# Column sums of the adjacency matrix read from its transposed blocks, and the layer norms of the first two graphs rearranged

**Trace summary.** How to read it: one execution, slowest core, us unless ns; L and a number is a source line. 1 busy time by engine, 2 the same in 40 slices (tenths; PEclk the granted TensorE clock), 3 DMA queues, 4 the chain that set the end, 5 groups by cost and what they waited for, 6 DMA issues and landing times.

```text
span 295.2 us, 3964 instructions; the slowest of 8 cores (292.6 to 295.2 us)
## 1 busy us (share of the span) xinstructions
PE 278.2 (94%) x1362; PEld 224.4 (76%) x1362; DVE 202.5 (69%) x529; ACT 168.4 (57%) x332; POOL 142.4 (48%) x166
## 2 busy tenths in 40 slices
PE   6699998999998799999999989889999999999996
PEld 6688886888873345688878676677889898888896
DVE  1588889899589978774656498975758857514412
ACT  2476997779855999267338545455836125423430
POOL 1438759978823467924988989900006401000000
PEclk9999999999999999999999999999999999999999
DMA  6998000000140000000030000003000000000002
GB/s 105 332 340 299 7 0 3 0 1 0 51 200 1 0 0 1 2 0 0 2 129 13 0 3 0 0 3 124 1 2 0 0 2 0 0 2 0 0 0 73
DMA packets 4196, 12.54 MB, mean 42 GB/s; under 512 B 592, under 2 KB 2000, under 8 KB 3280
## 3 DMA queue, kind: packets, MB, share of 16 engines
q1 hardware_dynamic: 4032, 12.26, 12.7%
q10 hardware_dynamic: 144, 0.02, 0.1%
HBM read 11.76 MB, written 0.52 MB: 42 GB/s over the span
## 4 chain that ended last, share of the span: by engine, by line
PE 74%; DVE 15%; ACT 5%; issue 3%; DMA 2%; POOL 1%; POOLq 0%; DVEq 0%; ACTq 0%
PE bank L56 18%; PE bank L58 17%; PE bank L57 17%; PE bank L958 6%; PE bank L1340 3%; PE bank L1934 2%; PE bank L485 2%; DMA H<-adj_dram 2%; DVE HN_lo L1474 1%; DVE p_diag L1089 1%; DVE WqT_lo L1763 1%; DVE lstm_cell L1437 1%; DVE bank L1435 1%; ACT lstm_gate_g L1383 1%; PE bank L1298 1%
## 5 line engine op out<-in xcount | busy, mean ns | idle before, releaser
L56 PE MATMUL bank<-AhT_hi,HN_hi 128*128 128x512 f32 x64 | 25.3, 396 | 1.5 <-POOL HN_lo L399 1.1
L579 ACT ACTIVATE XN<-x_rest,shift,rstd 128x128 f32<-128x128 f32 x56 | 23.1, 487 | 5.7 <-DVE shift L664 5.7
L57 PE MATMUL bank<-AhT_lo,HN_hi 128*128 128x512 f32 x64 | 24.9, 390 | 0.0
L1024 ACT ACTIVATE Y<-H,bn_shift,bn_scale 128x512 f32<-128x512 f32 x32 | 23.6, 806 | 2.3 <-PE bank L958 1.2
L58 PE MATMUL bank<-AhT_hi,HN_lo 128*128 128x512 f32 x64 | 24.9, 390 | 0.0
L958 PE MATMUL bank<-Y,W2T 128*128 128x512 f32 x48 | 21.8, 596 | 1.1 <-ACT Y L1024 1.1
L1383 ACT ACTIVATE bank<-bank,lstm_bias 128x256 f32<-128x256 f32 (+2 forms) x28 | 15.0, 537 | 12.7 <-PE bank L1340 9.6
L610 ACT ACTIVATE H<-bank,vec 128x512 f32<-128x512 f32 x32 | 21.1, 684 | 0.8 <-PE bank L58 0.3
L399 POOL TENSOR_TENSOR HN_lo<-XN,HN_hi 128x512 fp32r<-128x512 f32 (+1 forms) x14 | 17.8, 1268 | 6.7 <-DVE HN_hi L718 6.7
L711 DVE BATCH_NORM_STATS2 st<-H 128x6 f32<-128x512 f32 x30 | 18.8, 679 | 0.2
L958 PEld LDWEIGHTS bank<-Y,W2T 128*128 128x128 f32 x48 | 8.9, 190 | 11.6 <-issue 7.2
(11 more groups left out here) (351 smaller groups left out, 883.3 us busy)
## 6 DMA issues: line engine op xcount, KB each, us to landing
x_rest<-x_dram SPq DMA_DIRECT2D x3, 1024.0 KB, 12.8
H<-adj_dram SPq DMA_DIRECT2D x4, 256.0 KB, 8.1
AT_raw<-adjT_dram SPq DMA_DIRECT2D x1, 1024.0 KB, 17.6
P_raw<-adj_dram SPq DMA_DIRECT2D x1, 1024.0 KB, 19.9
WihT<-L_WihT_dram SPq DMA_DIRECT2D x1, 1024.0 KB, 5.5
WqT_raw<-adjT_dram SPq DMA_DIRECT2D x1, 1024.0 KB, 5.4
WhhT<-L_WhhT_dram SPq DMA_DIRECT2D x1, 768.0 KB, 7.0
X<-x_dram SPq DMA_DIRECT2D x2, 256.0 KB, 7.0
```

The costliest lines, as they stand in the source:

```text
L56: nc.tensor.matmul(out, w[0], m[0], start=first, stop=False)
L57: nc.tensor.matmul(out, w[0], m[1], start=False, stop=False)
L579: last = nc.scalar.activation(XN[s][:, t], xin(2 * q + s)[:, t], ACT.Relu, bias=shift[:, s, t:t + 1], scale=rstd[:, s, t:t + 1])
L1024: nc.scalar.activation(Y1[b % 4][:, h], H1[:, h, b], ACT.Relu, bias=bn_shift[:, h:h + 1], scale=bn_scale[:, h:h + 1]).then_inc(s_y, 1)
```

**Old kernel.**

| | us |
|---|---|
| median of 3 runs (lowest, highest) | 297.98 (297.12, 298.36) |
| the profiled execution's own time | 297.02 |
| span of its slowest core | 295.2 |
| TensorE busy in the span | 278.2 (94%) |
| VectorE, ScalarE, GpSimd busy | 202.5, 168.4, 142.4 |
| row sum of the second `adj` tile starts (its load has landed) | 9.73 |
| layer norm of graph 0 applied on ScalarE, from, to | 11.59, 13.24 |
| first aggregation starts on TensorE | 20.17 |
| granted TensorE clock from 9 to 150 us | 1.00 |

**Task.**

```python
h = jnp.maximum(_layernorm(x, axis=-1), 0.0)
# first layer:
A_norm = A + jnp.eye(n, dtype=A.dtype)
deg = jnp.sum(A_norm, axis=0) + jnp.sum(A_norm, axis=1) - jnp.diagonal(A_norm)
dinv = jax.lax.rsqrt(deg)
A_hat = A_norm * dinv[:, None] * dinv[None, :]
agg = jnp.einsum('nm,bmd->bnd', A_hat, features)
x = agg.reshape(-1, d)
h = jax.nn.relu(_batchnorm(x @ W1.T + b1, g1, be1))
...
```

**Change tried.** The column sums no longer come from matmuls with a tile of ones. TensorE transposes the 16 blocks of the unscaled `adj` (without its diagonal), and the free-axis sums of the four PSUM banks are taken two on VectorE and two on ScalarE. ScalarE also takes the row sum of the last `adj` tile. Graph 0's layer norm moves ahead of the row sums on VectorE; both parts of its features are made by GpSimd alone. Graph 1's layer norm moves behind the scaling of the rows, among the splits of the transposed matrix; the first half of its features is split by VectorE and the second half by GpSimd.

```diff
 # GpSimd
+            pool.wait_ge(s_xn[0], 1)
+            nc.gpsimd.tensor_copy(HN[0][0][:], XN[0][:]).then_inc(s_hn[0], 1)
+            pool.wait_ge(s_hn[0], 1)
+            nc.gpsimd.tensor_tensor(HN[0][1][:], XN[0][:], as_f32(HN[0][0][:]), ALU.subtract).then_inc(s_hn[0], 1)
             half = slice(0, NT // 2)
-            pool.wait_ge(s_xn[0], 1)
-            nc.gpsimd.tensor_copy(HN[0][0][:, half], XN[0][:, half]).then_inc(s_half, 1)
-            pool.wait_ge(s_half, 1)
-            nc.gpsimd.tensor_tensor(HN[0][1][:, half], XN[0][:, half], as_f32(HN[0][0][:, half]), ALU.subtract).then_inc(s_half, 1)
-            pool.wait_ge(s_hn[1], 1)
-            nc.gpsimd.tensor_tensor(HN[1][1][:], XN[1][:], as_f32(HN[1][0][:]), ALU.subtract).then_inc(s_hn[1], 1)
+            late = slice(NT // 2, NT)
+            pool.wait_ge(s_xn[1], 1)
+            nc.gpsimd.tensor_copy(HN[1][0][:, late], XN[1][:, late]).then_inc(s_deg, 1)
+            pool.wait_ge(s_deg, 3)
+            nc.gpsimd.tensor_tensor(HN[1][1][:, late], XN[1][:, late], as_f32(HN[1][0][:, late]), ALU.subtract).then_inc(s_deg, 1)
 # TensorE
-                    last = nc.tensor.matmul(bank[u][:, 0:P], rows_t, ones[:], start=(t == 0), stop=(t == NT - 1))
+                    last = nc.tensor.transpose(bank[u][:, t * P:(t + 1) * P], rows_t, ident[:])
                     if t == NT - 1:
-                        last.then_inc(s_col, 1)
+                        last.then_inc(s_AhT, 1)
             keep_running(WARM[1])
...
+                if (s, q) == (1, 0):
+                    for m in range(NT):
+                        if m == NT // 2:
+                            pe.wait_ge(s_deg, 4)
+                        last = products(bank[s][:], (HN[s][0][:, m], HN[s][1][:, m]), (AhT[0][:, m], AhT[1][:, m]), m == 0, m == NT - 1)
+                    last.then_inc(s_agg, 1)
 # ScalarE
             ln_std(0)
             ln_apply(0, 0)
-            ln_std(1)
-            ln_apply(1, 0)
+            act.wait_ge(s_A[NT - 1], 16)
+            nc.scalar.activation(XN[1][:].rearrange("p t f -> p (t f)"), As[:, NT - 1], ACT.Copy,
+                                 accum_out=rowsum[:, NT - 1:NT]).then_inc(s_sig, 1)
+            for k, u in enumerate(COLUMNS_BY_ACT):
+                act.wait_ge(s_AhT, u + 1)
+                act.wait_ge(s_sig, k + 2)
+                nc.scalar.activation(XN[1][:].rearrange("p t f -> p (t f)"), bank[u][:], ACT.Copy,
+                                     accum_out=colsum[:, u:u + 1]).then_inc(s_sig, 1)
+            act.wait_ge(s_deg, 1)
+            nc.scalar.activation(dstd[:], deg[:], ACT.Sqrt).then_inc(s_sig, 1)
+            act.wait_ge(s_deg, 2)
+            for t in range(SCALED_BY_DVE, NT):
+                act.wait_ge(s_loop, t + 1)
+                nc.scalar.activation(As[:, t], As[:, t], ACT.Identity, scale=dinv[:, t:t + 1]).then_inc(s_rows, 1)
...
             for u in range(NT):
                 AhT_hi(u)
+                if u == 1:
+                    ln_std(1)
+            ln_apply(1, 0)
 # VectorE
             row_sum(0)
             stats_of(0, 0).then_inc(s_mv, 1)
-            row_sum(1)
             aggregated(0)
-            row_sum(2)
             ln_rstd(0)
-            row_sum(3)
-            stats_of(0, 1).then_inc(s_mv, 1)
-            aggregated(1)
...
+            for t in range(1, NT - 1):
+                row_sum(t)
+            for u in COLUMNS_BY_DVE:
+                dve.wait_ge(s_AhT, u + 1)
+                nc.vector.tensor_reduce(colsum[:, u:u + 1], bank[u][:], AX.X, ALU.add).then_inc(s_col, 1)
...
+            nc.vector.scalar_tensor_tensor(out=deg[:], in0=rowsum[:], scalar=1.0, in1=colsum[:], op0=ALU.add, op1=ALU.add).then_inc(s_deg, 1)
...                                        # dinv, three of the four row scalings as before
-            nc.vector.tensor_tensor(HN[0][1][:, half], XN[0][:, half], as_f32(HN[0][0][:, half]), ALU.subtract).then_inc(s_hn[0], 1)
-            stats_of(1, 0)
-            dve.wait_ge(s_xn[1], 1)
-            nc.vector.tensor_copy(HN[1][0][:], XN[1][:]).then_inc(s_hn[1], 1)
+            stats_of(0, 1).then_inc(s_mv, 1)
+            aggregated(1)
             for u in range(NT):
...                                        # AhT_lo(u) as before
+                if u == 1:
+                    ln_rstd(1)
+            stats_of(1, 0)
+            first = slice(0, NT // 2)
+            dve.wait_ge(s_sig, 4 + len(COLUMNS_BY_ACT))
+            nc.vector.tensor_copy(HN[1][0][:, first], XN[1][:, first]).then_inc(s_hn[1], 1)
+            dve.wait_ge(s_hn[1], 1)
+            nc.vector.tensor_tensor(HN[1][1][:, first], XN[1][:, first], as_f32(HN[1][0][:, first]), ALU.subtract).then_inc(s_hn[1], 1)
```

More of the change, by code:

```diff
@@ L191, in graph_stack_kernel @@
         deg = L0.take("deg", [P, NT])
+        colsum = L0.take("colsum", [P, NT])
         dstd = L0.take("dstd", [P, NT])
@@ L271, in graph_stack_kernel @@
         s_lw = sem("lstm_weights_loaded")
-        s_sig = sem("alpha_sigmoid_then_degree_root_ready")
+        s_sig = sem("alpha_sigmoid_then_sums_degree_root_and_graph_half_ready_on_scalar")
         s_P = sem("diffusion_matrix_parts_ready")
@@ L279, in graph_stack_kernel @@
         s_col = sem("column_sums_ready")
-        s_deg = sem("degree_then_inverse_root_ready")
+        s_deg = sem("degree_then_inverse_root_then_second_graph_late_parts_ready")
         s_rows = sem("rows_scaled")
-        s_AhT = sem("scaled_adj_transposed")
+        s_AhT = sem("adj_then_scaled_adj_transposed")
         s_Ahhi = sem("AhT_hi_ready")
@@ L294, in graph_stack_kernel @@
         s_half = sem("graph_half_ready")
+        COLUMNS_BY_DVE = (0, 2)
+        COLUMNS_BY_ACT = (1, 3)
         s_agg = sem("l0_aggregated")
@@ L368, in self_loops @@
                 pool.wait_ge(s_off, t + 1)
-                pool.wait_ge(s_row, t + 1)
+                if t < NT - 1:
+                    pool.wait_ge(s_row, t + 1)
+                else:
+                    pool.wait_ge(s_sig, 2)
                 nc.gpsimd.tensor_tensor(diagonal_block(t), diagonal_block(t), ident[:], ALU.add).then_inc(s_loop, 1)
@@ L478, in _ @@
                 nc.tensor.matmul(bank[7][:, 0:P], ones[:], ones[:], start=True, stop=True)
+            pe.wait_ge(s_const, 4)
             for t in range(NT):
@@ L483, in _ @@
                     rows_t = A_offdiag[:, t] if u == t else As[:, t, u * P:(u + 1) * P]
-                    last = nc.tensor.matmul(bank[u][:, 0:P], rows_t, ones[:], start=(t == 0), stop=(t == NT - 1))
+                    last = nc.tensor.transpose(bank[u][:, t * P:(t + 1) * P], rows_t, ident[:])
                     if t == NT - 1:
-                        last.then_inc(s_col, 1)
-            pe.wait_ge(s_const, 4)
+                        last.then_inc(s_AhT, 1)
             keep_running(WARM[1])
-            pe.wait_ge(s_deg, NT)
+            pe.wait_ge(s_deg, 2)
             pe.wait_ge(s_rows, NT)
@@ L499, in agg @@
                 if (s, q) == (0, 1):
-                    pe.wait_ge(s_half, 3)
-                aggregate(bank[s][:], HN[s], AhT).then_inc(s_agg, 1)
+                    pe.wait_ge(s_half, 1)
+                if (s, q) == (1, 0):
[4 more added lines that the diff above has]
+                    last.then_inc(s_agg, 1)
+                else:
+                    aggregate(bank[s][:], HN[s], AhT).then_inc(s_agg, 1)
             def w1(q, s):
@@ L510, in w1 @@
                              (AG[s][0][:], AG[s][1][:]), True, True).then_inc(s_w1, 1)
-            pe.wait_ge(s_half, 2)
             pe.wait_ge(s_hn[0], 2)
@@ L555, in ln_std @@
                 nc.scalar.activation(std[:, ss], mv[:, ss, :, 1], ACT.Sqrt, bias=eps_col[:]).then_inc(s_std, 1)
[L557 to L566, removed]
             def ln_apply(s, q):
-                if q == 0 and s == 1:
-                    beside_second_graph(0)
                 act.wait_ge(s_rstd, 2 * group(q, s) + 2)
-                if q == 1 and s == 0:
-                    act.wait_ge(s_half, 2)
+                if q == 1 and s == 1:
+                    act.wait_ge(s_deg, 4)
                 if q > 0:
@@ L576, in ln_apply @@
                 for t in range(NT):
-                    if q == 0 and s == 1 and t == 1:
-                        beside_second_graph(t)
                     last = nc.scalar.activation(XN[s][:, t], xin(2 * q + s)[:, t], ACT.Relu,
                                                 bias=shift[:, s, t:t + 1], scale=rstd[:, s, t:t + 1])
+                    if q == 0 and s == 1 and t == NT // 2 - 1:
+                        last.then_inc(s_sig, 1)
                 last.then_inc(s_xn[s], 1)
@@ L584, in _ @@
             ln_apply(0, 0)
-            ln_std(1)
-            ln_apply(1, 0)
+            act.wait_ge(s_A[NT - 1], 16)
[12 more added lines that the diff above has]
+                nc.scalar.activation(As[:, t], As[:, t], ACT.Identity, scale=dinv[:, t:t + 1]).then_inc(s_rows, 1)
             def AhT_hi(u):
-                act.wait_ge(s_AhT, u + 1)
```

(25 more changed lines are left out.)

**Estimate beforehand.** TensorE was taken to bound the kernel from the first aggregation on, a chain of small steps before it. The third aggregation's delay carries to the end: 297.98 + 0.8 = 298.8 us; predicted 298.7 us, range 297.6 to 300.0.

**Effect.** Change in run time: +1.2%.

The changed kernel takes 301.64 us against 298.05 us, a ratio of 1.0119 with a 95% interval of 1.0094 to 1.0145: 3.6 us slower, outside the predicted range (297.6 to 300.0). The changed kernel's profiled execution has a span of 299.1 us on its slowest core, core 5; before it was 295.2 us on core 6.

What follows compares the result with a forecast made beforehand.

Steps and rivals of the forecast that it cites:

- TensorE runs without a break only behind the third aggregation, and GpSimd decides when it starts: Third aggregation: TensorE waits for GpSimd's low part, which starts about 0.8 us later; TensorE begins near 28.9, not 28.05.
- the stretch after the transposes: First to third aggregation: second starts about 1 us earlier, not 2; third begins near 28.9 us, not 28.05.
- the inverse root 2 us earlier: Start-up chain: inverse root ends near 14.3 us, not 16.43, and transposes start about 2 us earlier.
- the credit: Start-up gain: TensorE needs about 0.5 us after adj's last block, not some 4.5; transposes start about 2 us earlier.
- The way named to the other side: ScalarE's accumulating passes cost 0.3 us more each, GpSimd's late half starts 0.9 us later: 299.9 us; slower by over 0.5%: 0.21.

**Why the prediction was wrong.**

**The main cause of the 3.6 us** is that graph 1's layer norm moved behind the splits of the transposed matrix, with its features split between VectorE and GpSimd. On the slowest core ScalarE applies it from 20.39 us on and GpSimd's queue starts at 22.12; TensorE needs 10.77 us from the first to the third aggregation in place of 7.88, on all cores alike. With only this norm and its features put back to the old order, and the other parts of the change kept, the stretch took 7.84 us and the kernel 297.92 us, no different from the kernel before (0.9993, 0.9962 to 1.0025). In the mean span of all cores that is 3.1 of the 3.5 us lost (298.0 with the change, 294.9 so, 294.5 before).

**Right: TensorE runs without a break only behind the third aggregation, and GpSimd decides when it starts.** The trace of the changed kernel shows a wait of 1.36 us for GpSimd's low part. With that low part moved ahead of two small jobs, and nothing else, the wait fell to 0.20 us and the time from 301.64 to 300.58 us. That is less than half of the loss: the second aggregation also waits 0.96 us, for VectorE's half of graph 1's features. Behind the third aggregation TensorE's waits are alike in both kernels, among them 1.1 us for another low part of GpSimd's; so "without a break" was too strong, but the delay is carried on.

**Right in size: the stretch after the transposes.** The prediction let the first aggregation come about 2 us earlier and the third at 28.9 us. That is nearly 3 us lost between the two, and 2.89 us were measured. Two smaller misses offset each other in this total, which is luck. The second aggregation was to start 1 us earlier, so 3.8 us behind the first; on the slowest core it took 4.13 us, against 2.82 before. From the second to the third it took 6.67 us, not the 6.9 forecast. VectorE's half of graph 1's low part took 0.90 us there, where an operation of the same size took 0.42 us before; GpSimd worked on the other half for most of these 0.90 us (22.59 to 23.31 us).

**Wrong: the inverse root 2 us earlier.** This is the step that failed, and it was the credit in the sum: the new column sums were to bring the inverse root, and with it the first aggregation, about 2 us forward. Over the cores the inverse root starts at 15.30 us in the median, 1.3 us later than before (13.96), not 2 us earlier. The kernel that differs only in GpSimd's order further back shows 14.91, so about 1 us later is what the traces bear out. The 16.43 us of the prediction were the end of that operation on the slowest core, whose second tile of `adj` landed at 9.77 us; on the other seven the inverse root started at 13.4 to 14.4 us. Counted from a late landing the chain does get shorter: 4.88 or 4.89 us on the three cores of the changed kernel where that tile landed behind 10 us, 6.49 us on the slowest core before. Even there the credit is 1.6 us and not 2.1, as TensorE needed about 1.6 us behind the last block of `adj` (12.34 to 13.94 us on the slowest core), where the prediction had 0.5. Its pace of 16 transposes in 1.94 us was that of the later, scaled blocks; four of the unscaled ones took 1.06 us. And where `adj` comes early, three things stand in the new chain. Its second row sum, for which GpSimd's next diagonal block waits, stands behind graph 0's norm, whose root ScalarE can take only after two table loads of 1.28 us each that follow the load of the small vectors (at 9.68 us on core 0); on that core the tile was there at 7.93 us, the row sum began at 10.28 and the inverse root at 15.46. The timeline of that core shows the wait:

```profile
7.93 0.29 POOL L380 TENSOR_SCALAR_AFFINE_SELECT A_offdiag<-H 128x128 f32<-128x128 f32 x1 [1.08 <-DMA H<-adj_dram]
...
9.68 0.28 ACT L569 ACTIVATE std<-mv,eps_col 128x4 f32<-128x4 f32 x1
...
10.28 1.27 DVE L651 TENSOR_REDUCE rowsum<-H 128x1 f32<-128x512 f32 x2
...
11.11 0.45 POOL L376 TENSOR_TENSOR H<-H,ident 128x128 f32<-128x128 f32 x1 [2.17 <-DVE rowsum L651]
```

The passes on ScalarE run one after the other behind that norm, 0.60 us and 0.20 us for the read of the accumulator each. And on five of the eight cores the sum that gives the degree took 0.47 to 0.83 us, not 0.16, beside the low part of graph 0 that GpSimd now makes whole; with the column sums changed alone it took 0.16 us on all eight. How the delay divides between the three isn't shown. With the column sums changed alone in the kernel before, the time was 297.82 us against 298.15 (over 25 runs): no gain and no loss that can be measured.

**What this makes of the sum.** 298.0 us plus 2.9 us for the stretch, and nothing for the credit, is 300.9 us; measured were 301.6. The 0.7 us left lie within the uncertainty of the ratio (1.0094 to 1.0145 is 2.8 to 4.3 us). The later start adds little: with graph 1's norm put back the first aggregation still came 0.94 us later than before in the median of the cores, yet the mean span was only 0.4 us longer. With the row sums put back the mean span stayed at 298.0 us, so which piece of the start costs the 0.4 us stays open.

**The way named to the other side** was slower accumulating passes on ScalarE, 0.3 us more each, that push GpSimd's late half back by a further 0.9 us, at 299.9 us (298.8 and 0.9 make 299.7). GpSimd did finish that half 1.2 us behind the forecast, at 23.31 us, not 22.1. But the passes came 0.78 us apart, only 0.17 us more than the 0.61 us of a plain pass, and with them in place and graph 1's norm put back the kernel took 297.92 us. So the kernel was slower, but not by this way.

**What to carry to other kernels.**

Before a gain in a start-up chain is counted from the slowest core, look up the same moment on all cores: a load that landed late on one core can make a step look critical that is hidden on the others. Two traces of the same start can differ too, here by 0.4 us in the median of the cores, so a small gain there needs many runs. When work is moved behind another stage, follow the queue of the engine that finishes it: here jobs of GpSimd that nobody waited for became a wait of TensorE, because the engine that ran them started later and had only 0.73 us to spare. A credit in front and a debt behind it are worth separate experiments, since a wrong credit hides a debt that was sized correctly.

**What the runs showed of the hardware.**

The sum that gives the degree, a small operation of VectorE with two inputs in SBUF, stood still while GpSimd worked on its low part, which reads SBUF too. First on core 0 of the changed kernel, where GpSimd's low part runs beside it (timeline):

```profile
13.89 1.27 POOL L388 TENSOR_TENSOR HN_lo<-XN,HN_hi 128x512 fp32r<-128x512 f32 x1
...
14.36 0.83 DVE L695 SCALAR_TENSOR_TENSOR deg<-rowsum,colsum 128x4 f32<-128x4 f32 x1 [0.63 <-ACT XN L592]
```

then on core 1, where the low part is nearly over:

```profile
13.20 1.27 POOL L388 TENSOR_TENSOR HN_lo<-XN,HN_hi 128x512 fp32r<-128x512 f32 x1
...
14.46 0.16 DVE L695 SCALAR_TENSOR_TENSOR deg<-rowsum,colsum 128x4 f32<-128x4 f32 x1 [0.53 <-ACT XN L592]
```

It took 0.83 us and ended at 15.19, right behind GpSimd's end at 15.16; alone it took 0.16. Four of the eight cores show 0.82 or 0.83 us and a fifth 0.47; on all five it ended 0.01 to 0.03 us behind GpSimd. The Trainium skill says in "SBUF — State Buffer", section "SBUF: two separate sides", that VectorE and GpSimd arbitrate for one port pair as an exclusive lock, held for the whole instruction, and that a VectorE operation with two SBUF inputs contends for it with a GpSimd operation that reads SBUF. The trace agrees: the operation ended 0.03 us behind GpSimd's, and did not merely run slower.

Four transposes of the unscaled blocks took 1.06 us (at 12.67 us), sixteen of the scaled blocks 1.94 us, or 0.12 us each, with a granted clock of 1.00 (2.4 GHz) in both stretches. I had expected the second pace in both places. TensorE had been idle for 4.34 us shortly before the slower ones, but on core 0 four of them took 1.06 us as well, behind an idle time of 0.28 us. The scaled ones can be slow too. With the row sums put back TensorE was idle for about 2 us ahead of them, and on cores 3 and 5 the granted clock then fell to 0.50 (1.2 GHz); core 3:

```profile
15.59 3.49 PE L499 MATMUL bank<-ident,H 128*128 128x128 f32 x16 [2.07 <-DVE H L696]
```

Core 0 of that run had been idle for 2.15 us, kept 1.00 and took 1.94 us. No run here separates the reasons.
